# Audio tower on one core: transposed frames in one buffer in place of two, and a main loop of one block in place of two

## The chip, the cores and the metric

The kernel runs on one core of a Trainium2 chip. A core has five engines with their own instruction streams, which meet only at semaphores: TensorE (PE; its weight loads are listed as PEld), VectorE (DVE), ScalarE (ACT), GpSimd (POOL) and SyncE (SP), which here only issues DMAs. The metric is the device time of one execution in microseconds (us), the median of three runs.

## The reference

256 clips of 16,000 samples are cut into 32 frames of 512 samples, so there are 8,192 rows of 512 channels. Each row goes through a DCT, an attention layer over the 32 frames of its clip, and a layer of eight expert matrices, of which each row uses one.

```python
def reference(x, ...):
    h = _L0_tok_ref(x)                                  # einsum('bfh,kh->bfk', frames, D): an orthonormal DCT
    h = h + _L0_attn_ref(_layernorm(h, axis=-1), ...)   # 8 heads, and points whose distance enters the scores
    h = h + _L0_ffn_ref(_layernorm(h, axis=-1), W)      # expert chosen by channel 0 of the normed row
    return h
...
        logits_s = jnp.einsum('bhid,bhjd->bhij', q_s, k_s) * d ** (-0.5)
        pdist2 = qsq[..., :, None] + ksq[..., None, :] - 2.0 * dot
        logits = logits_s - pdist2 * pscale[None, :, None, None]
        attn = jax.nn.softmax(logits, axis=-1)
        out_s = jnp.einsum('bhij,bhjd->bhid', attn, v_s)
...
        for k in range(N_BINS):
            sel = (memf == k)[:, None].astype(x.dtype)
            out = out + sel * (xf @ W[k])
```

## The kernel before, in words

The first and longer part goes over 16 blocks of 512 rows, four tiles (t = 0 to 3) of 128 rows each. The second part goes over 71 tiles of rows sorted by expert. Every engine's program is written out by hand: what stands in a `body` runs in that order, and `wait_ge` on a semaphore holds an engine until another has come so far. All products are made of three matmuls per 128 channels (high x high, high x low, low x high parts of the numbers), so one product of a tile with 512 columns is 12 matmuls (`accumulate`, L1169).

In a block, PE does in this order:

- `features`: ten products of the block's transposed frames (`xt_h`, `xt_l`: "frames_t_high", "frames_t_low") with the query and key weights, into the banks `qk`. ACT copies them to SBUF.
- `transpose_frames`: the frames of the *next* block, folded by POOL (`fold_tile`), are transposed tile by tile into the banks `tr` ("transposed"). ACT copies them (`frames_high`), DVE subtracts (`frames_low`). They are written into the second of two buffers, `xt_h[b]`, `xt_l[b]`.
- `channels`: the DCT of a tile, left in a bank of `out_bank` for `project` to add to.
- `scores`: 256 small matmuls of 32 columns.
- `values`: four products of the frames with the value weight; ACT copies each to `v`.
- `attend`: a tile's probabilities times its values, into the pair of banks `tr_pair` or `sc_pair`. ACT and DVE split the result into high and low parts (`attended_low`, "attended_t_low").
- `project`: the output product of a tile, which waits for `attended_low`. DVE makes the new row from it (`h1_tile`).

Beside that DVE makes the softmax: `shift` (maximum and difference), ACT's exponent, `total` (sum and reciprocal), POOL's normalising (L515) and `spread` (four transposes into `prob_t`). SP loads the samples two blocks ahead and stores the rows; towards the end it loads the eight expert matrices, whose buffer lies over tiles of the first part, as these come free.

Because the buffers alternate, and with them the names in the instructions, the loops of PE, DVE and ACT hold two blocks, an even and an odd one; blocks 0 and 1 stand in front of the loop and 14 and 15 behind it. POOL's and SP's loops hold one block.

Of the kernel before, what the change touches and what calls it, by code (L numbers as in the profile page):

```python
# [112 lines left out]
def audio_tower(nc, x, ln_g, ln_b, wq, bq, wk, bk, wv, bv, wqp, bqp, wkp, bkp, wo, bo, pscale, w_ffn,  # L113
# [11 lines left out]
    with ctx:  # L125
# [13 lines left out]
        out_bank = [qk[0], qk[1], ro[0], ro[1]]  # L139

# [61 lines left out]
        xt_h0 = sb("frames_t_high0", [P, CC, BLOCK], f32r, part1)  # L202
        xt_l0 = sb("frames_t_low0", [P, CC, BLOCK], f32r, part1)
# [3 lines left out]
        kf = sb("k_features", [P, HEADS, BLOCK], f32, part1)  # L207
        v = sb("v", [P, T, C], f32, part1)
# [35 lines left out]
        xt_h1 = sb("frames_t_high1", [P, CC, BLOCK], f32r, part1)  # L244
        xt_l1 = sb("frames_t_low1", [P, CC, BLOCK], f32r, part1)
# [6 lines left out]
        xt_h, xt_l = (xt_h0, xt_h1), (xt_l0, xt_l1)  # L252
# [85 lines left out]
        def _(sp):  # L338
# [90 lines left out]
        def _(pool):  # L429
# [70 lines left out]
            def body(i, nxt, first, second):  # L500
                put_scales(i, first)
                if not first:
                    scatter_ids(i - 1, second)
                if nxt:
                    pool.wait_ge(scale_put, i + 1)
                    z_scale(i + 1)
                    for t in range(T):
                        fold_tile(i + 1, t, False)
                if first:
                    pool.wait_ge(wf_low, 4 * CC)  # L510
                    pool.memset(prob_t[:, :, :, :], 0.0).then_inc(prob_t_zero, 1)
                for t in range(T):
# [3 lines left out]
                                       ALU.mult).then_inc(normed, 1)  # L516
                if not first:
# [68 lines left out]
        def _(act):  # L586
# [60 lines left out]
            def frames_high(a, b, t):  # L647
                act.wait_ge(frames_t, a * T + t + 1)
                if t == 0 and not first_block(a) and not (isinstance(a, int) and a == 1):
                    act.wait_ge(wo_mm, T * (a - 1))  # L650
                act.activation(xt_h[b][:, :, t * P:(t + 1) * P], tr[t % 2].rearrange("p (c r) -> p c r", c=CC),  # L651
# [11 lines left out]
            for t in range(T):  # L663
                frames_high(0, 0, t)
# [43 lines left out]

            def expert_high(e):
# [4 lines left out]
            def body(i, b, nxt, first):  # L714
                point_features(i, 0, first)
                point_features(i, 1, first)
                for m in range(PAIRS):
                    for side in range(2):
# [6 lines left out]
                        if nxt and n >= T:  # L725
                            frames_high(i + 1, 1 - b, n - T)
# [5 lines left out]
                for t in range(T):  # L732
                    act.wait_ge(v_mm, i * T + t + 1)
# [727 lines left out]
```

## Time and profile before

| | |
|---|---|
| median of three runs | 1516.28 us (1512.19 to 1521.04) |
| profiled execution | 1522.09 us, span of the trace 1519.9 us |
| PE busy | 1344.4 us, 88% of the span |
| DVE, ACT, POOL busy | 49%, 31%, 29% |
| granted PE clock, mean | 0.946 of full speed |
| first part, blocks 1 to 15 | 157.5 us to some 1240 us, 68.7 to 75.7 us a block |

Busy time is the share in which an engine executes anything; matmuls are pipelined, so a busy PE is not necessarily a PE at its peak. The granted clock has two levels, 2.4 GHz (1.00) and 1.2 GHz (0.50), and a mean over a stretch says how much of it was at which. Idle time of PE stands in the trace beside the instruction that ended it, with the engine that released it; "issue" is idle time for which no semaphore answers.

### The profile page before, as it was taken

The numbers are of one execution on the slowest core, as the hardware profiler recorded it, in microseconds if no ns is written. First come the engines' busy times: TensorE is split into PE (matmuls) and PEld (weight loads), VectorE is DVE, ScalarE is ACT, GpSimd is POOL, SyncE is SP. The second block draws the span as 40 slices with busy tenths as digits, with TensorE's granted clock in tenths as the row PEclk, the third lists the DMA queues.
The fourth block names the chain that finished last, engine by engine and source line by source line (L and its number), as shares of the span: only waits on it lengthen the run. The fifth ranks groups of instructions, "written<-read, shape, count | busy, mean of one in ns | idle before, by whom it ended". The sixth has DMA issues, their size and how long they took to land. (4 is left out here: it accounts for less than half of the span.)

```text
span 1519.9 us, 31643 instructions
## 1 busy us (share of the span) xinstructions
PE 1344.4 (88%) x12062; PEld 1086.7 (72%) x12063; DVE 749.1 (49%) x1695; ACT 477.0 (31%) x821; POOL 438.4 (29%) x638
## 2 busy tenths in 40 slices
PE   3898988999899989998989898989999845999997
PEld 3677777777777777777777677767777734878876
DVE  5345463536263636445444445353635265656664
ACT  3442414142424242423324142414152340111111
POOL 3120313131313131312313031313132023556554
PEclk9789999899999999999999899999999986999999
DMA  9130504050403131322314050404011432444443
GB/s 200 44 47 9 69 23 56 22 56 30 49 29 49 40 39 42 36 52 27 61 21 73 9 69 11 68 16 62 29 23 43 146 111 77 157 144 152 157 148 103
DMA packets 52223, 98.77 MB, mean 65 GB/s; under 512 B 13886, under 2 KB 14270, under 8 KB 52106
## 3 DMA queue, kind: packets, MB, share of 16 engines
q1 hardware_dynamic: 34290, 60.18, 22.0%
q0 software_dynamic: 13712, 35.86, 7.6%
q10 hardware_dynamic: 4104, 0.93, 0.5%
q8 instruction: 103, 1.69, 0.5%
q14 instruction: 14, 0.11, 0.0%
HBM read 49.96 MB, written 35.82 MB: 56 GB/s over the span
## 5 line engine op out<-in xcount | busy, mean ns | idle before, releaser
L1169 PE MATMUL qk_out<-frames_t_high,wqk_high 128*128 128x512 f32 (+1 forms) x640 | 259.6, 406 | 4.4 <-issue 3.0
L1169 PE MATMUL qk_out<-frames_t_high,wqk_low 128*128 128x512 f32 (+1 forms) x640 | 253.8, 397 | 0.0
L1169 PE MATMUL qk_out<-frames_t_low,wqk_high 128*128 128x512 f32 (+1 forms) x640 | 253.1, 395 | 0.0
L1169 PE MATMUL row_out<-w_ffn_halves,z_t_high 128*128 x568 | 184.6, 406 | 4.6 <-DVE result L1125 2.1
L515 POOL TENSOR_TENSOR prob<-prob,prob_scale 128x256 f32<-128x256 f32 x64 | 39.6, 618 | 386.2 <-DVE prob_scale L925 386.2
L1169 PEld LDWEIGHTS qk_out<-frames_t_high,wqk_high 128*128 128x128 f32 (+1 forms) x640 | 117.8, 184 | 34.7 <-issue 5.0
L1169 PEld LDWEIGHTS qk_out<-frames_t_high,wqk_low 128*128 128x128 f32 (+1 forms) x640 | 117.7, 184 | 32.2
L1169 PEld LDWEIGHTS qk_out<-frames_t_low,wqk_high 128*128 128x128 f32 (+1 forms) x640 | 118.2, 185 | 28.8
L1169 PEld LDWEIGHTS row_out<-w_ffn_halves,z_t_high 128*128 128x128 f32 x568 | 103.3, 190 | 28.8 <-issue 9.6
L847 DVE TENSOR_TENSOR frames_t_low<-transposed,frames_t_high 128x512 fp32r<-128x512 f32 x64 | 44.2, 691 | 148.1 <-ACT frames_t_high L651 148.1
L938 DVE STREAM_TRANSPOSE prob_t<-prob 32x256 f32<-32x256 f32 x256 | 111.3, 435 | 3.1
L736 ACT ACTIVATE v<-row_out 128x512 f32<-128x512 f32 x64 | 38.3, 598 | 237.1 <-PE row_out L1169 237.1
L1169 PE MATMUL row_out<-w_ffn_halves,z_t_low 128*128 x284 | 112.3, 395 | 0.0
L701 ACT ACTIVATE k_features<-qk_out,bias_scalar 64x512 f32<-64x512 f32 x128 | 87.6, 684 | 75.6 <-PE qk_out L1169 72.8
L1169 PE MATMUL row_out<-wv_high,frames_t_high 128*128 128x512 f32 x256 | 110.1, 430 | 0.0
L760 ACT ACTIVATE z_t_high<-transposed 128x512 fp32r<-128x512 f32 x71 | 42.5, 599 | 214.6 <-PE transposed L1411 214.6
L701 ACT ACTIVATE q_features<-qk_out,bias_scalar 64x512 f32<-64x512 f32 x128 | 87.5, 684 | 68.4 <-PE qk_out L1169 66.8
L1169 PE MATMUL row_out<-wv_low,frames_t_high 128*128 128x512 f32 x256 | 107.5, 420 | 0.0
L1169 PE MATMUL row_out<-wv_high,frames_t_low 128*128 128x512 f32 x256 | 106.6, 416 | 0.0
L496 POOL DMA_INDIRECT row_table<-row_id,slot_index x64 | 66.6, 1041 | 126.2 <-DVE slot_index L999 104.2
L529 POOL TENSOR_SCALAR var_eps<-h 128x1 f32<-128x1 f32 x64 | 12.3, 192 | 312.2 <-DVE h L963 312.2
L823 DVE TENSOR_SCALAR centred<-centred,next_scales 128x512 f32<-128x512 f32 x64 | 42.1, 719 | 118.5 <-POOL next_scales L465 118.5
(206 smaller groups left out, 2643.3 us busy)
## 6 DMA issues: line engine op xcount, KB each, us to landing
h_rows<-h SPq DMA_DIRECT2D x64, 257.5 KB, 2.6
samples<-in_x SPq DMA_DIRECT2D x64, 128.0 KB
w_ffn_halves<-in_L_ffn_W SPq DMA_DIRECT2D x8, 1024.0 KB, 7.4
samples<-in_x SPq DMA_DIRECT2D x64, 120.0 KB
q_features<-v SPq DMA_DIRECT2D x66, 96.0 KB
k_features<-v SPq DMA_DIRECT2D x66, 96.0 KB
gathered<-h_rows,index_now POOLq DMA_INDIRECT x71, 3.4
out<-result,index_now POOLq DMA_INDIRECT x71, 2.9
```

Source lines behind the costliest of these rows:

```text
L496: pool.indirect_dma_start(out=table, out_offset=bass.IndirectOffsetOnAxis(ap=slot[:, t:t + 1], axis=0), in_=row_id[:, t:t + 1], in_offset= ...
L515: pool.tensor_tensor(pr, pr, rc[:, t, :].unsqueeze(2).to_broadcast([P, HEADS, FRAMES]), ALU.mult).then_inc(normed, 1)
L529: pool.tensor_scalar(var1[:, t:t + 1], h1[:, t, C + 1:C + 2], 1.0, EPS, ALU.mult, ALU.add).then_inc(var1_p, 1)
L701: act.activation(f[rows, 2 * m + j, :], qk[side][rows, :], ACT.Identity, scale=HD ** -0.5 if side == 0 else 1.0, bias=bias_s[rows, side * ...
L736: act.activation(v[:, t, :], ro[t % 2][:, :], ACT.Copy).then_inc(v_ev, 1)
L760: act.activation(z2t_h[:, k, :, :], tr[k].rearrange("p (c r) -> p c r", c=CC), ACT.Copy)\
L823: dve.tensor_scalar(xc[:, t, :], xc[:, t, :], nxt_scale[:, RS, t:t + 1], None, ALU.mult)\
L847: dve.tensor_tensor(xt_l[b][:, :, cols], tr[t % 2].rearrange("p (c r) -> p c r", c=CC), xt_h[b][:, :, cols], ALU.subtract).then_inc(xt_low, 1)
L938: last = dve.transpose(prob_t[q, t, :, at:at + 32], prob[q, t, :, :])
L1169: last = pe.matmul(out_ap, w, m, start=start and n == 1, stop=stop and n == 3 * len(pairs), skip_group_check=not (start and stop))
```

## The change

The transposed frames have one buffer. A tile of it is overwritten with the next block's frames as soon as its last reader in this block is through, so the transposes move out of the features: tiles 0 and 1 are transposed between the values of tiles 1 to 3, tiles 2 and 3 between the projects. Tiles 0 and 1 use the banks `tr`, tiles 2 and 3 the banks `qk`, which are also those of output tiles 0 and 1. `attend` uses the two pairs of banks the other way round. The loops of PE and DVE hold one block and run from block 2 to 14, ACT's from 1 to 14.

On ACT, DVE and POOL the steps are put in a matching order: ACT copies values later (three exponents first), DVE does `frames_low` between the softmax steps and between the output tiles, and `spread` of tile 3 behind the first two `attended_low`. POOL folds two tiles early and two behind the normalising, and scatters the row ids behind the first two folds. DVE scales the next block's rows before it works out the slots. SP loads expert 2 after the last scores in place of the last features, and expert 4 after `project` of tile 1 of the last block in place of the last scores.

```diff
+        frames_bank = [tr[0], tr[1], qk[0], qk[1]]
...
-            return (tr_pair, sc_pair)[t % 2][:, :, 0:CC * P // 2].rearrange("p two (c q) -> p two c q", c=CC)
+            return (sc_pair, tr_pair)[t % 2][:, :, 0:CC * P // 2].rearrange("p two (c q) -> p two c q", c=CC)
...
-            for e in (0, 1, 2):
+            for e in (0, 1):
                 load_expert(e)
             sp.wait_ge(scored, PAIRS * NBLOCK)
-            for e in (3, 4):
+            for e in (2, 3):
                 load_expert(e)
+            store_h1(NBLOCK - 1, 0)
+            sp.wait_ge(wo_mm, T * (NBLOCK - 1) + 2)
+            load_expert(4)
             sp.wait_ge(pv_mm, T * NBLOCK)
             load_expert(5)
...
@@ POOL, body
-                if not first:
-                    scatter_ids(i - 1, second)
                 if nxt:
                     pool.wait_ge(scale_put, i + 1)
                     z_scale(i + 1)
-                    for t in range(T):
+                    for t in range(2):
                         fold_tile(i + 1, t, False)
+                if not first:
+                    scatter_ids(i - 1, second)
...
+                if nxt:
+                    for t in range(2, T):
+                        fold_tile(i + 1, t, False)
...
@@ ACT, body
                 for t in range(T):
-                    act.wait_ge(v_mm, i * T + t + 1)
-                    if t == 0:
-                        act.wait_ge(points_in, PD * (i + 1))
-                    act.activation(v[:, t, :], ro[t % 2][:, :], ACT.Copy).then_inc(v_ev, 1)
-                    for e in ((0, 1), (2, 3), (), ())[t]:
-                        exponent(i, e)
+                    exponent(i, t)
+                    if t == 2:
+                        value(i, 0)
+                value(i, 1)
+                if nxt:
+                    frames_high(i + 1, 0)
+                value(i, 2)
+                if nxt:
+                    frames_high(i + 1, 1)
+                value(i, 3)
...
@@ DVE, body
                 total(i, 2)
                 spread(i, 1, first)
+                if nxt:
+                    frames_low(i + 1, 0)
                 total(i, 3)
                 spread(i, 2, first)
-                spread(i, 3, first)
+                if nxt:
+                    frames_low(i + 1, 1)
                 attended_low(i, 0)
                 attended_low(i, 1)
+                spread(i, 3, first)
                 h1_tile(i, 0, first)
...
@@ PE
             def transpose_frames(a, t, first):
                 pe.wait_ge(folded, 2 * (a * T + t + 1))
-                if t >= 2:
-                    pe.wait_ge(xt_low, a * T + t - 1)
-                elif not first:
+                if first and t >= 2:
+                    pe.wait_ge(wf_low, 2 * CC)
+                elif not first and t < 2:
                     pe.wait_ge(ot_low, T * (a - 1))
                     pe.wait_ge(xt_low, T * a)
+                elif not first:
+                    pe.wait_ge(h1_ready, T * (a - 1) + t - 1)
...
-                elif t == 1:
+                elif t == 0:
                     pe.wait_ge(shifted, T * (i + 1))
                 elif nxt:
-                    pe.wait_ge(xt_low, T * (i + 2))
+                    pe.wait_ge(xt_low, T * (i + 1) + 2)
...
-                channels(i, b, 0, first)
+                channels(i, 0, first)
                 scores(i, first)
-                for t in range(T):
-                    values(i, b, t, first)
+                channels(i, 1, first)
+                values(i, 0, first)
+                values(i, 1, first)
+                if nxt:
+                    transpose_frames(i + 1, 0, False)
+                values(i, 2, first)
+                if nxt:
+                    transpose_frames(i + 1, 1, False)
+                values(i, 3, first)
                 attend(i, 0, nxt)
                 attend(i, 1, nxt)
-                channels(i, b, 1, first)
+                channels(i, 2, first)
                 project(i, 0, first)
                 attend(i, 2, nxt)
-                channels(i, b, 2, first)
+                channels(i, 3, first)
                 project(i, 1, first)
+                if nxt:
+                    transpose_frames(i + 1, 2, False)
                 attend(i, 3, nxt)
                 project(i, 2, first)
-                channels(i, b, 3, first)
+                if nxt:
+                    transpose_frames(i + 1, 3, False)
                 project(i, 3, first)
...
-            with pe.Fori(1, NBLOCK // 2 - 1) as j:
-                body(2 * j, 0, True, False, False)
-                body(2 * j + 1, 1, True, False, False)
-            body(NBLOCK - 2, 0, True, False, False)
-            body(NBLOCK - 1, 1, False, False, False)
+            with pe.Fori(2, NBLOCK - 1) as i:
+                body(i, True, False, False)
+            body(NBLOCK - 1, False, False, False)
```

What this makes of the programs is seen at three places. The first is DVE in the middle of a block, between the softmax and the output tiles; L938 is a `spread` of one tile (x4) or two (x8), L943 `attended_low`. Before:

```order
L938 STREAM_TRANSPOSE prob_t<-prob 32x8x32 x4
L921 TENSOR_REDUCE prob_sum<-prob 128x8
L923 RECIPROCAL prob_scale<-prob_sum 128x8
L925 TENSOR_SCALAR prob_scale<-prob_scale,scales 128x8
L938 STREAM_TRANSPOSE prob_t<-prob 32x8x32 x8
L943 TENSOR_TENSOR attended_t_low<-transposed,attended_t_high 128x2x4x64
L943 TENSOR_TENSOR attended_t_low<-scores,attended_t_high 128x2x4x64
```

and now (L949 is `spread`, L858 `frames_low`, L954 `attended_low`):

```order
L949 STREAM_TRANSPOSE prob_t<-prob 32x8x32 x4
L858 TENSOR_TENSOR frames_t_low<-transposed,frames_t_high 128x4x128
L932 TENSOR_REDUCE prob_sum<-prob 128x8
L934 RECIPROCAL prob_scale<-prob_sum 128x8
L936 TENSOR_SCALAR prob_scale<-prob_scale,scales 128x8
L949 STREAM_TRANSPOSE prob_t<-prob 32x8x32 x4
L858 TENSOR_TENSOR frames_t_low<-transposed,frames_t_high 128x4x128
L954 TENSOR_TENSOR attended_t_low<-scores,attended_t_high 128x2x4x64
L954 TENSOR_TENSOR attended_t_low<-transposed,attended_t_high 128x2x4x64
L949 STREAM_TRANSPOSE prob_t<-prob 32x8x32 x4
```

The spread of tile 3 went behind the two `attended_low`, and `frames_low` of tiles 0 and 1 came in ahead of them. The second place is DVE at the end of a block, from the third output tile (`h<-row_out`) on. Before:

```order
L943 TENSOR_TENSOR attended_t_low<-scores,attended_t_high 128x2x4x64
L956 SCALAR_TENSOR_TENSOR h<-row_out,scales,out_bias 128x2x256
L960 BN_STATS stat<-h 128x6
L963 BN_AGGR h<-stat 128x2
L968 TENSOR_SCALAR channel<-h 128x1
L956 SCALAR_TENSOR_TENSOR h<-row_out,scales,out_bias 128x2x256
```

and now:

```order
L858 TENSOR_TENSOR frames_t_low<-qk_out,frames_t_high 128x4x128
L954 TENSOR_TENSOR attended_t_low<-transposed,attended_t_high 128x2x4x64
L979 TENSOR_SCALAR channel<-h 128x1
L965 REGISTER_ALU
L967 SCALAR_TENSOR_TENSOR h<-row_out,scales,out_bias 128x2x256
L971 BN_STATS stat<-h 128x6
L974 BN_AGGR h<-stat 128x2
L858 TENSOR_TENSOR frames_t_low<-qk_out,frames_t_high 128x4x128
L979 TENSOR_SCALAR channel<-h 128x1
```

`frames_low` of tiles 2 and 3 now stand here, one ahead of the last `attended_low` and one behind the third output tile. The third place is PE at its last transposes of a block. Before, they stand between the last product of the features and the first of `channels`:

```order
L1169 MATMUL qk_out<-frames_t_low,wqk_high 128x512
L1169 MATMUL qk_out<-frames_t_high,wqk_low 128x512
L1177 ISA
L1184 MATMUL transposed<-small,folded_tiles 128x128 x4
L1322 REGISTER_ALU
L1169 MATMUL qk_out<-dct_high,frames_t_high 128x256
L1169 MATMUL qk_out<-dct_low,frames_t_high 128x256
```

and now between the projects of tiles 2 and 3, with the next block's features behind those:

```order
L1182 MATMUL row_out<-wo_low,attended_t_high 128x512
L1182 MATMUL row_out<-wo_high,attended_t_low 128x512
L1191 ISA
L1200 MATMUL qk_out<-small,folded_tiles 128x128 x4
L1182 MATMUL row_out<-wo_high,attended_t_high 128x512
L1182 MATMUL row_out<-wo_low,attended_t_high 128x512
```

The transposes moved from the middle of the block to its end and write a bank of `qk` in place of one of `tr`.

## Rows read from the trace of the kernel before

**Rows 1.** Waits of PE, blocks 3 to 14: us in total, times, longest.

```profile
PE scores L1283 <- issue: 34.6, 17, 2.4
PE qk_out L1169 <- DVE attended_t_low L943: 29.2, 12, 2.5
PE transposed L1184 <- POOL folded_tiles L455: 7.5, 12, 0.6
PE qk_out L1169 <- issue: 3.0, 5, 0.6
```

**Rows 2.** Stretches: length, busy by engine (instructions), granted clock, DMA, GB/s.

```profile
301.05:1164.83 863.78, 789.49 (x8029) 637.03 (x8028) 414.30 (x1008) 297.75 (x528) 209.04 (x360) 0.96 0.25 40
1027.37:1096.17 68.80, 63.54 (x670) 51.52 (x669) 34.52 (x84) 24.86 (x44) 17.42 (x30) 1.00 0.28 43
```

**Rows 3.** Timeline of PE, scores and values of block 12: start, length [idle before].

```profile
986.34 1.30 PE L1283 MATMUL scores<-k_features,q_features 128*32 128x32 f32 x126
989.98 1.67 PE L1283 MATMUL scores<-k_features,q_features 128*32 128x32 f32 x128 [2.33 <-issue]
993.72 0.26 PE L1283 MATMUL scores<-k_features,q_features 128*32 128x32 f32 x2 [2.08 <-issue]
...
994.51 0.63 PE L1169 MATMUL row_out<-wv_low,frames_t_high 128*128 128x512 f32 x1
```

**Rows 4.** Timeline of PE in block 13, features to channels(1).

```profile
1057.60 0.60 PE L1184 MATMUL transposed<-small,folded_tiles 128*128 128x128 f32 x4
1057.95 0.37 PE L1169 MATMUL qk_out<-dct_high,frames_t_high 128*128 128x256 f32 x1
...
1065.08 0.40 PE L1169 MATMUL row_out<-wv_high,frames_t_high 128*128 128x512 f32 x1
...
1075.41 0.69 PE L1314 MATMUL transposed<-prob_t,v 64*64 64x64 f32 x32
...
1076.50 0.38 PE L1169 MATMUL qk_out<-dct_high,frames_t_high 128*128 128x256 f32 x1
```

**Rows 5.** DMA queues of 520.37:667.23 (two blocks), then 1360:1490 (second loop), and its stretch.

```profile
q8 instruction: 13, 0.21, 0.6%
...
q0 software_dynamic: 6145, 19.44, 47.2%
...
1360.00:1490.00 130.00, 128.62 (x626) 104.66 (x627) 78.79 (x156) 23.13 (x40) 77.43 (x78) 1.00 0.47 150
```

**Rows 6.** Timeline of DVE in block 13, scores to the first output tile.

```profile
1064.44 0.42 DVE L913 TENSOR_REDUCE score_max<-scores 128x8 f32<-128x256 f32 x1 [3.91 <-PE scores L1283]
...
1065.25 0.41 DVE L913 TENSOR_REDUCE score_max<-scores 128x8 f32<-128x256 f32 x1
...
1075.41 0.42 DVE L921 TENSOR_REDUCE prob_sum<-prob 128x8 f32<-128x256 f32 x1
...
1076.24 3.60 DVE L938 STREAM_TRANSPOSE prob_t<-prob 32x256 f32<-32x256 f32 x8
1079.87 0.69 DVE L943 TENSOR_TENSOR attended_t_low<-transposed,attended_t_high 128x512 fp32r<-128x512 f32 x1
...
1083.84 0.75 DVE L956 SCALAR_TENSOR_TENSOR h<-qk_out,scales,out_bias 128x512 f32<-128x512 f32 x1 [2.68 <-PE qk_out L1169]
...
1085.52 0.66 DVE L943 TENSOR_TENSOR attended_t_low<-transposed,attended_t_high 128x512 fp32r<-128x512 f32 x1
```

**Rows 7.** Costliest groups of the page: busy us, mean ns, idle before.

```profile
L847 DVE TENSOR_TENSOR frames_t_low<-transposed,frames_t_high 128x512 fp32r<-128x512 f32 x64 | 44.2, 691 | 148.1 <-ACT frames_t_high L651 148.1
...
L736 ACT ACTIVATE v<-row_out 128x512 f32<-128x512 f32 x64 | 38.3, 598 | 237.1 <-PE row_out L1169 237.1
```

**Rows 8.** Waits of PE over the whole span.

```profile
PE qk_out L1169 <- DVE attended_t_low L943: 38.6, 16, 2.5
...
PE transposed L1184 <- POOL folded_tiles L455: 13.2, 17, 2.5
```

**Rows 9.** DMA issues of the expert matrices: count, KB each, median us to landing.

```profile
w_ffn_halves<-in_L_ffn_W SPq DMA_DIRECT2D x8, 1024.0 KB, 7.4
```

More of the change, by code:

```diff
@@ L645, in folded_high, with frames_high @@
                     act.activation(wv_h[:, cc, :], ro[u % 2][:, :], ACT.Copy).then_inc(wf_high, 1)
[L647 removed]
+            def frames_high(a, t):
                 act.wait_ge(frames_t, a * T + t + 1)
[L649 to L651 removed]
+                act.activation(xt_h[:, :, t * P:(t + 1) * P], frames_bank[t][:, :].rearrange("p (c r) -> p c r", c=CC),
                                ACT.Copy).then_inc(xt_high, 1)
@@ L707, in exponent, with value @@
                 act.activation(prob[:, t, :, :], prob[:, t, :, :], ACT.Exp).then_inc(exped, 1)
+            def value(i, t):
+                act.wait_ge(v_mm, i * T + t + 1)
+                if t == 0:
+                    act.wait_ge(points_in, PD * (i + 1))
+                act.activation(v[:, t, :], ro[t % 2][:, :], ACT.Copy).then_inc(v_ev, 1)
             def expert_high(e):
@@ L712, in expert_high, with body @@
                 act.activation(we[:, at:at + EW], we_raw[:, e, 1, :], ACT.Copy).then_inc(we_high, 1)
-            def body(i, b, nxt, first):
+            def body(i, nxt, first):
                 point_features(i, 0, first)
@@ L859, in _ @@
             for t in range(T):
-                frames_low(0, 0, t)
+                frames_low(0, t)
             dve.wait_ge(bw_mm, 3)
@@ L1011, in expert_low, with body @@
                                   ALU.subtract).then_inc(we_low, 1)
-            def body(i, b, nxt, first, second):
+            def body(i, nxt, first, second):
                 if first:
@@ L1019, in body @@
                     value_weight_low()
+                if nxt:
+                    scale_rows(i + 1)
                 if not first:
                     slots(i - 1, second)
-                if nxt:
-                    scale_rows(i + 1)
-                    for t in range(T):
-                        frames_low(i + 1, 1 - b, t)
                 if first:
@@ L1028, in body @@
                 dve.wait_ge(scale_put, i + 1)
-                shift(i, 0, first)
-                shift(i, 1, first)
-                shift(i, 2, first)
+                for t in range(T):
+                    shift(i, t, first)
                 total(i, 0)
-                shift(i, 3, first)
                 total(i, 1)
@@ L1248, in output_bias, with features @@
                 last.then_inc(ob_mm, 1)
-            def features(i, b, s, side, first):
+            def features(i, s, side, first):
                 if first and s == 0:
@@ L1263, in features @@
                         [((wqk_h[:, side, cc, cols], wqk_l[:, side, cc, cols]),
-                          (xt_h[b][:, cc, :], xt_l[b][:, cc, :])) for cc in range(CC)])\
+                          (xt_h[:, cc, :], xt_l[:, cc, :])) for cc in range(CC)])\
                     .then_inc((q_mm, k_mm)[side], 1)
@@ L1285, in scores, with values @@
                     last.then_inc(scored, 1)
-            def values(i, b, t, first):
+            def values(i, t, first):
                 if t >= 2:
@@ L1317, in attend, with channels @@
                 last.then_inc(pv_mm, 1)
-            def channels(i, b, t, first):
+            def channels(i, t, first):
                 if t < 2:
@@ L1352, in rank, with body @@
                           start=False, stop=True).then_inc(rank_mm, 1)
-            def body(i, b, nxt, first, second):
+            def body(i, nxt, first, second):
                 n = 0
@@ L1358, in body @@
                     for side in range(2):
-                        features(i, b, s, side, first)
+                        features(i, s, side, first)
                         if n == 1 and not first:
@@ L1365, in body @@
                             folded_weight(3 * CC + n - 2)
-                        if nxt and n >= 6:
-                            transpose_frames(i + 1, n - 6, False)
                         n += 1
```

67 lines of the change are left out of this document (33 added, 34 removed).

## The prediction

> **What bounds the kernel now.** I read the waits of TensorE (PE) first, over blocks 3 to 14, the steady part of the loop. PE waited 34.6 + 29.2 + 7.5 + 3.0 = 74.3 us for four things [rows 1]. The busy times say how much of the 863.8 us that is: PE was busy for 789.5 us [rows 2], and 863.8 - 789.5 = 74.3, so these four waits are all of PE's idle time. No other engine is near: DVE was busy for 414 us of it. So PE is the bound, and a change here is worth what it takes out of PE's stretch.
>
> Block 13 shows what is left without waits: 68.8 us long, PE busy 63.54 us, granted clock 1.00 [rows 2]. Twelve such blocks would be busy for 762.5 us, not 789.5: the 27.0 us between are the same matmuls at the lower clock (mean 0.96). The row of scores in block 12 shows how it comes about: the stream stops twice for over 2 us, and the value products behind it start with matmuls of 0.63 us [rows 3], where the same product takes 0.40 us in block 13 [rows 4]. The reader is to see that PE was idle before it was slow.
>
> The largest wait, 34.6 us in 17 pieces, is put down to "issue": no engine released it. Rows 3 show its rhythm: 126, 128 and 2 score matmuls, each with a weight load, so 256 instructions between stops. The queue of instruction fetches fits: two blocks of the loop made 13 fetches in 0.21 MB, 16 KB each [rows 5]. So 16 KB hold 256 instructions; the score matmuls use that up in under 2 us, and PE waits for the next piece. The second loop of the program shows the opposite: 626 matmuls and 627 loads in 130 us, by the code passes of 8 tiles x 16 matmuls = 256 instructions, and the only queue that moved anything was that of the row transfers: not one instruction fetch [rows 5]. A loop of that length is held on the chip and run again; a loop of two blocks, 2 x (670 + 669) = 2,678 instructions [rows 2], is fetched anew on every pass.
>
> **The loop of one block.** After the change PE's loop has 1,339 matmuls and loads and some register instructions, between the 256 that are held and the 2,678 that are not. Bounds: if it is held, the fetch stalls of 34.6 us and the 3.0 us at the branch go in all passes but the first; if not, they stay and the branch is taken twice as often. I take held. 1,339 / 256 is 5.2 pieces, so it lies in six or seven, and with one fetched ahead it needs seven or eight. What holds the short loop (two pieces and one ahead) has three or four; sizes that double from four to the twelve or thirteen that would hold the long loop have only eight between them, and eight are enough. I put that at six to one.
>
> The Trainium skill (Runtime: NRT & Kernel Launch, section on instruction fetch mechanics) has a rule against this change: a taken branch whose target lies outside the current two pages forces a fetch before the engine goes on, so unrolled code is preferred. By it 13 branches in place of 6 would stall and the result would be the first rival below. The same section gives PE a store of 2,048 instructions, and by that figure the loop of one block fits and the sum below stands. The trace agrees with the second: the short loop branches back without a fetch.
>
> **The new order.** I follow one block from the end of scores (0), with durations of block 13: transposes take 0.35 us per tile; the last 45 value matmuls take 1075.41 - 1065.08 = 10.33 us, so the 12 of a tile 2.75; a pair of attends 1.1 us [rows 4]. Project has the shape of values, 2.75 us, channels half its columns, about 1.5. PE then has: channels(1) to 1.5, values 0 and 1 to 7.0, transposes 0 to 7.35, values 2 to 10.1, transposes 1 to 10.45, values 3 to 13.2, attend 0 and 1 to 14.3, channels(2) to 15.8, and project 0 is next.
> DVE in the same time, in its new order [rows 6]: four shifts of 0.8 (3.3), totals of 0.83 and spreads of 1.8 (total 0, 1, spread 0, total 2, spread 1: 9.4), frames_low 0 of 0.7 [rows 7] (10.1), total 3, spread 2 (12.7), frames_low 1 (13.4). Its input, ACT's copy of tile 1, is done at about 11.5 (0.6 us, behind the copy of values 2 [rows 7]). Attend 1 needs frames_low 1 (it writes that bank) and comes at 13.75: DVE is ahead by 0.3. ACT copies attended 0 at about 14.0 to 14.6, attended_low 0 is done at 15.4 and project 0 comes at 15.8: the 2.4 us wait is gone, since spread 3 now stands behind attended_low and not ahead of it. Before, 3.6 us of two spreads ended just as attended_low began [rows 6].
>
> At the end of the block DVE must write frames_low 3 before the features of the next block may start (one buffer). From the end of project 2: h(2) with its statistics 1.7, frames_low 3 0.7, hand-over 0.2, 2.6 in all, while PE has transposes 3 and project 3, 0.35 + 2.75 = 3.1. So the slack is 0.5 us, where it was a whole stage. Transposes 2 and 3 write the banks of h(0) and h(1), which are read 3 us before. The folds for tiles 2 and 3 are queued on POOL behind the four normalisings and have over 8 us. The wait of 7.5 us for folds goes: transposes no longer stand in the features, where the fold had just ended, but some 15 us later.
>
> Three hand-overs with 0.3 to 0.5 us of slack may leak. Unknown; nothing below, above the 0.6 us that the branch costs today [rows 1]; I take 0.3 us per block.
>
> **Sum.** Blocks 3 to 14: 12 x (63.54 + 0.3) = 766.1 in place of 863.8: -97.7 (74.3 of waits + 27.0 of clock - 3.6). Blocks 0, 1, 2 and 15 run unrolled or on the first pass and keep their fetch stalls. They lose the project wait, 38.6 - 29.2 = 9.4 us, and the fold wait: 2.5 in block 0 (the longest) and 0.6 in 1 and 2 [rows 1, 8]. For the clock I count 2.2 us: 27.0 us over 12 blocks and two places is 1.1 per place, twice. That is -15.3. At the end, expert weights 2 and 4 are loaded later, so those of 4 to 7 move while the last ids are scattered; bounds: 0, and one landing of 7.4 us [rows 9]; I take +2, since three of four loads stood there before. Loads 0 to 3 lie beside the last block. Setup: the four transposes there wait for folds as before: 0.
> -97.7 - 15.3 + 2 = -111.0. The profiled execution took 1522.1 us (span 1519.9), 0.4% over the median of 1516.3. The forecast is 1411 for such an execution and 1516.3 - 111.0 = 1405 for the median.
>
> **The rivals.** (1) The loop of one block is not held, so the change does not do what it is laid out for. Then 34.6 us stay, the branch costs 0.6 in 12 blocks in place of 0.3 (+3.6), and half of the slow clock stays (13.5): 1405 + 51.7 = 1457; with one stop of 2 us per block and no slow clock 1433, with two in each and all of it 1485. For it speaks that every fetch of the long loop is repeated; against it, that the short loop is not fetched at all. 0.13.
> (2) The three close hand-overs do not hold: each leaks 0.5 to 1 us and the clock falls once per block (1.1): some 3 us in 14 blocks, 1405 + 42 = 1447 (1437 to 1463). For it: slack of 0.3 to 0.5 us at the end of long chains. Against it: the sums above do not overrun at any. 0.08.
> (3) Slower: the features of a block wait for frames_low 3, because DVE reaches it late behind h(2) in each block, and the clock falls behind the wait. It decides from 111 / 14 = 7.9 us per block, so a delay of 6.8 us plus 1.1; at 7 us it gives 1405 + 14 x 8.1 = 1518, and 8 us 1532. Against it: only h(2) and a small operation stand ahead of it. 0.03.
>
> **How the numbers follow.** The forecast has 0.76, with a range of its own of 1390 (no leak, no cost at the end, a few us more in blocks 0 and 2, the spread of runs) to 1424 (all leaks at their upper bound, 7 us at the end). To leave out no more than 2 in 10 the range takes in most of the second case and the lower part of the first: 1390 to 1450. About 0.5%, 7.6 us, is what a measurement of this kernel can tell from no change: (1) and (2) are faster too, so faster 0.96, same 0.01 (the third near its turning point), slower 0.03.
>
> **What would show it.** Right: instruction fetches in the first passes and then none until the last block, no "issue" wait at the scores in blocks 3 to 14, blocks of about 64 us at a granted clock of 1.00, no wait of project for attended_low. Wrong: 6 or 7 fetches per block (rival 1); PE waiting at the features for frames_low, at attend for frames_low 1, or at project (2, 3); a clock that falls though PE does not wait, against which I have only blocks 13 and 14.

## The result, and the profile after the change

The changed kernel takes 1492.65 us (median of four, 1491.41 to 1500.88) against 1516.47 us for the kernel before beside it: a ratio of 0.9854 (0.9808 to 0.99). That is 23.8 us, where 111 had been forecast, and outside the range. The profiled execution took 1492.04 us, its span 1490.2 us.

The waits of PE in blocks 3 to 14 (us in total, times, longest) answer to [rows 1]:

```profile
PE scores L1299 <- issue: 51.9, 24, 8.5
PE scores L1299 <- ACT k_features L703: 4.5, 12, 0.4
```

Three of the four waits of before are gone: none of project for `attended_t_low` (29.2 us before), none for folds (7.5), none at the branch (3.0). But the "issue" wait at the scores, which was to go, grew from 34.6 to 51.9 us.

The stretches of blocks 3 to 14, of block 3 and of block 14, with the columns of [rows 2]:

```profile
296.82:1137.59 840.77, 783.82 (x8030) 641.93 (x8028) 420.97 (x1009) 298.15 (x528) 207.96 (x360) 0.96 0.22 40
296.82:371.18 74.36, 65.45 (x670) 53.83 (x669) 35.12 (x85) 24.84 (x44) 17.34 (x30) 0.93 0.22 39
1071.00:1137.59 66.59, 64.03 (x671) 52.23 (x669) 35.15 (x85) 24.85 (x44) 17.33 (x30) 1.00 0.12 28
```

The twelve blocks take 840.8 us where 766.1 were forecast (863.8 before). Block 3 is 7.8 us longer than block 14 with the same 670 matmuls, so the cost falls over the run: the stops at the scores are 11.1, 9.0 and 8.5 us in blocks 1, 2 and 3 and 2.1 us in block 14.

The instruction fetches are not the cause. The DMA queues of the stretch 300 to 1130 are two, and neither is that of instructions, which stands in [rows 5] with 13 fetches for two blocks:

```profile
q1 hardware_dynamic: 19391, 32.81, 22.5%
q0 software_dynamic: 1536, 0.03, 0.1%
```

The timeline of PE in block 3 shows another rhythm than [rows 3]:

```profile
326.80 1.87 PE L1299 MATMUL scores<-k_features,q_features 128*32 128x32 f32 x193 [0.37 <-ACT k_features L703]
337.22 1.10 PE L1299 MATMUL scores<-k_features,q_features 128*32 128x32 f32 x63 [8.54 <-issue]
338.25 0.58 PE L1182 MATMUL qk_out<-dct_high,frames_t_high 128*128 128x256 f32 x1
```

The same in block 4:

```profile
401.17 1.25 PE L1299 MATMUL scores<-k_features,q_features 128*32 128x32 f32 x120 [0.37 <-ACT k_features L703]
403.75 0.68 PE L1299 MATMUL scores<-k_features,q_features 128*32 128x32 f32 x24 [1.33 <-issue]
408.88 1.75 PE L1299 MATMUL scores<-k_features,q_features 128*32 128x32 f32 x112 [4.46 <-issue]
```

The stop comes after 193 matmuls in block 3, after 120 and 144 in block 4, after 99 and 153 in block 14: at no fixed place in the program. Before, the even blocks of the loop stopped after 126 and 254 matmuls, 256 instructions apart (block 8 only after 254), and the odd ones after 208: fixed places. Behind the stop the matmuls run at the lower clock again (0.58 us and then 0.41, where 0.28 is the length of the same product ahead of the scores; the granted clock is 0.93 over block 3 and 1.00 over block 14).

What else the change put there stands on POOL. In block 3, first the last fold and the first and last of four scatter DMAs after the change, then those DMAs, and the start of the scores, in block 3 of the kernel before:

```profile
318.06 0.74 POOL L456 TENSOR_TENSOR folded_tiles<-centred 128x256 f32<-128x256 f32 x1
...
319.98 1.08 POOL L497 DMA_INDIRECT row_table<-row_id,slot_index  x1 [1.02 <-DVE slot_index L1010]
...
323.92 0.96 POOL L497 DMA_INDIRECT row_table<-row_id,slot_index  x1 [0.30 <-issue]
```

```profile
311.73 1.09 POOL L496 DMA_INDIRECT row_table<-row_id,slot_index  x1 [7.29 <-DVE slot_index L999]
...
315.65 0.96 POOL L496 DMA_INDIRECT row_table<-row_id,slot_index  x1 [0.30 <-issue]
```

```profile
333.22 0.89 PE L1283 MATMUL scores<-k_features,q_features 128*32 128x32 f32 x80
```

The scatter of the row ids, 4 x 128 words of 4 bytes, ended on POOL 16.6 us ahead of the scores before (316.61 and 333.22) and ends 1.9 us ahead of them now (324.88 and 326.80). Block 0, which has no scatter ahead of it, has only its fetch stop of 2 us; block 15, whose scatter still stands early, stops for 5.5 us as it did for 4.7 before, with fetches beside the expert loads.

### The profile page after: what moved, and what is told of

Its sections match the earlier page's. It is cut to its first block and busy times, and to the rows that moved or that the text cites. A ratio compares the mean times of both kernels' runs of the same rounds, so it can differ in the third digit from the quotient of the medians.

```text
span 1490.2 us, 31827 instructions
## 1 busy us (share of the span) xinstructions
PE 1330.2 (89%) x12062; PEld 1087.3 (73%) x12063; DVE 756.2 (51%) x1695; ACT 477.8 (32%) x821; POOL 436.8 (29%) x638
## 5 line engine op out<-in xcount | busy, mean ns | idle before, releaser
L1182 PE MATMUL qk_out<-frames_t_high,wqk_high 128*128 128x512 f32 (+1 forms) x640 | 254.6, 398 | 1.4 <-DVE wqk_low L845 1.4
L924 DVE TENSOR_REDUCE score_max<-scores 128x8 f32<-128x256 f32 x64 | 26.6, 416 | 265.2 <-PE scores L1299 265.2
L1299 PE MATMUL scores<-k_features,q_features 128*32 128x32 f32 x4096 | 54.4, 211 | 85.0 <-issue 79.3
L1182 PEld LDWEIGHTS row_out<-w_ffn_halves,z_t_high 128*128 128x128 f32 x568 | 103.4, 190 | 29.2 <-issue 9.8
L1299 PEld LDWEIGHTS scores<-k_features,q_features 128*32 128x32 f32 x4096 | 48.9, 122 | 91.6 <-issue 90.9
L949 DVE STREAM_TRANSPOSE prob_t<-prob 32x256 f32<-32x256 f32 x256 | 111.3, 435 | 2.7
L1182 PE MATMUL row_out<-wv_high,frames_t_high 128*128 128x512 f32 x256 | 105.1, 410 | 0.0
L1182 PE MATMUL row_out<-wv_low,frames_t_high 128*128 128x512 f32 x256 | 101.6, 397 | 0.0
L1182 PE MATMUL row_out<-wv_high,frames_t_low 128*128 128x512 f32 x256 | 101.3, 396 | 0.0
L533 POOL TENSOR_SCALAR var_eps<-h 128x1 f32<-128x1 f32 x64 | 12.2, 190 | 273.7 <-DVE h L974 273.7
```

Of the source, the lines that this page charges most:

```text
L533: pool.tensor_scalar(var1[:, t:t + 1], h1[:, t, C + 1:C + 2], 1.0, EPS, ALU.mult, ALU.add).then_inc(var1_p, 1)
L924: dve.tensor_reduce(mx[:, t, :], s, XA, ALU.max).then_inc(max_d, 1)
L949: last = dve.transpose(prob_t[q, t, :, at:at + 32], prob[q, t, :, :])
L1182: last = pe.matmul(out_ap, w, m, start=start and n == 1, stop=stop and n == 3 * len(pairs), skip_group_check=not (start and stop))
L1299: last = pe.matmul(sc[t // 2][32 * c:32 * c + 32, t % 2, hd, :], qf[:, hd, cols], kf[:, hd, cols], start=True, stop=True)
```

## Experiments

Theory S says that the scatter, moved close to the scores, stops PE in them. Its rivals: D, PE stops after a long dense stretch; L, the loop of one block delivers its instructions too slowly.

**The scatter back at its old place** (e1), **left out** (e2), **behind the scores** (e4). The edit of e1; e4 puts the two lines of `scatter_ids` behind the last folds instead and leaves DVE alone, e2 replaces the indirect DMAs with copies.

```diff
 POOL         put_scales(i, first)
+                if not first:
+                    scatter_ids(i - 1, second)
...
-                if not first:
-                    scatter_ids(i - 1, second)
 DVE
-                if nxt:
-                    scale_rows(i + 1)
                 if not first:
                     slots(i - 1, second)
+                if nxt:
+                    scale_rows(i + 1)
```

> The changed kernel with one part undone: the scatter of the row ids goes back to the start of POOL's body, and DVE works out the slots before it scales the rows, as in the kernel before. All else stays, the loop of one block too. Theory S (the four indirect DMAs that now end 2 us ahead of the scores stop PE in them): the scores of blocks 2 to 14 run without a stop, 2.8 us in place of 5.5 to 12.5, the clock stays at 1.00 there, a block takes about 63 us in place of 66.6 to 74.8, and the time is 1492 - 13 x 7.2 - 8 (block 1) = about 1390. Theory D (the features now run 30 us with no pause, and PE stops after such a stretch whatever the others do) and theory L (a loop of one block gives its instructions too slowly for 256 score matmuls in 3 us): the stops stay, 51.9 us in the window from 300 to 1130, and the time is 1492 within 5.

> The changed kernel without the indirect DMAs of the blocks: POOL copies the ids within the chip at the same place instead, and only those of the last block are scattered, so that most rows are missing in the output and the stage after the blocks does other work; what counts is where block 15 ends (1211 us in the changed kernel). Theory S: no stop at the scores of blocks 1 to 14 other than fetches of 2 us in blocks 1 and 2, block 15 ends at about 1211 - 13 x 7.2 - 8 = 1110. Theories D and L: the stops stay, block 15 ends at 1205 to 1215. A fourth way, that POOL's order and not its DMAs matters, gives the same as D and L.

> The changed kernel with the scatter behind the last folds on POOL, so that it falls beside the attended products and projections, some 15 to 20 us behind the scores. Theory S: the scores run without a stop in blocks 3 to 14; the 128 attended matmuls of a block, short ones too, may stop in their place for up to what the scores lost (2 to 11 us per block). If the stop belongs to the scores alone, nothing stops and a block takes about 63 us. Theories D and L: the scores stop as in the changed kernel, 51.9 us in 300 to 1130.

e1 takes 1398.28 us (1396.54 to 1401.43), 0.9193 (0.9143 to 0.9242) of the kernel before. The only wait of PE in its blocks 3 to 14, their stretch and block 13, the scores of block 3 and the last scatter ahead of them:

```profile
PE scores L1299 <- ACT k_features L703: 4.5, 12, 0.4
```

```profile
282.76:1043.35 760.59, 756.12 (x8029) 618.99 (x8028) 411.15 (x1009) 298.44 (x528) 208.13 (x360) 1.00 0.28 44
916.59:979.97 63.38, 63.01 (x670) 51.58 (x669) 34.26 (x85) 24.87 (x44) 17.34 (x30) 1.00 0.31 45
```

```profile
297.83 0.95 POOL L497 DMA_INDIRECT row_table<-row_id,slot_index  x1 [0.30 <-issue]
312.75 2.43 PE L1299 MATMUL scores<-k_features,q_features 128*32 128x32 f32 x256 [0.37 <-ACT k_features L703]
```

256 score matmuls in 2.43 us without a break, the clock at 1.00 throughout, blocks 4 to 14 63.38 us each. In e2 block 15 ends at 1111.9 us (1110 expected) and blocks 3 to 14 take 760.8 us. In e4 they take 760.7 us, and the attended matmuls don't stop in place of the scores; e4 as a whole took 1410.5 us in its one execution, 12.2 us over e1, of which 6.3 us are a wait of PE for `attended_t_low` in block 1. S stands; D and L fall, since e1 keeps the dense features and the loop, and so does POOL's order as a cause of its own, since e2 keeps that.

**The loop alone** (e3: e1 with two blocks in PE's loop) **and the scatter alone** (e10: the kernel before with only the scatter and the slots moved).

```diff
 e3
-            with pe.Fori(2, NBLOCK - 1) as i:
-                body(i, True, False, False)
+            with pe.Fori(1, NBLOCK // 2 - 1) as j:
+                body(2 * j, True, False, False)
+                body(2 * j + 1, True, False, False)
+            body(NBLOCK - 2, True, False, False)
```

> The first of these kernels with two blocks in PE's loop again (6 passes, then block 14 by itself), so that the buffers, the order and the place of the scatter are one thing and the length of the loop another. If fetches of 16 KB stop the scores: 6 or 7 per block again, 2 to 4.5 us of stops per block at the scores (34.6 us in 12 blocks before) with slow clock behind some of them, 50 to 70 us over the first of these kernels. If the loop of one block is no gain, the two times agree within 8 us.

> The kernel before with one part of the change alone: the scatter behind the folds on POOL, and the slots behind the scaling on DVE; two transposed buffers, the loop of two blocks and the old order of PE stay. If the place of the scatter costs by itself: the scores of blocks 3 to 14 stop for 34.6 us of fetches and 2 to 6 us per block more, 60 to 105 us in all, and with slow clock behind it the kernel is 30 to 90 us slower than before. If the stops need the new order too: 34.6 us of stops and the time of before within 8 us.

e3 takes 1448.88 us, a ratio of 0.9515 (0.9463 to 0.9567): 50.6 us over e1. Its waits in blocks 3 to 14, and the queue of fetches there (packets, MB, share):

```profile
PE scores L1299 <- issue: 31.5, 16, 3.6
PE scores L1299 <- ACT k_features L703: 4.2, 11, 0.4
PE qk_out L1182 <- issue: 2.4, 5, 0.5
```

```profile
q8 instruction: 75, 1.23, 0.6%
```

With the longer loop the fetches are back, six per block, and with them nearly the 34.6 us of [rows 1]. So that wait of before was fetches, as the prediction had it, and the loop of one block is what removes it.

e10 takes 1600.82 us (1595.14 to 1606.92), 1.0511 (1.0459 to 1.0563) of the kernel before: the scatter at its new place costs 75 us by itself, without a new order or a single buffer. Its waits in blocks 3 to 14, then block 3 (last scatter DMA, scores):

```profile
PE scores L1284 <- issue: 84.0, 36, 10.6
PE qk_out L1170 <- DVE attended_t_low L943: 28.9, 12, 2.5
```

```profile
344.50 0.96 POOL L496 DMA_INDIRECT row_table<-row_id,slot_index  x1 [0.30 <-issue]
345.83 1.73 PE L1284 MATMUL scores<-k_features,q_features 128*32 128x32 f32 x174
358.17 1.46 PE L1284 MATMUL scores<-k_features,q_features 128*32 128x32 f32 x82 [10.61 <-issue]
```

The stops grew by 49.4 us, to 84.0, and the old wait of project is untouched.

**How close, and which writes.** e8 puts the scatter between the scales and the folds. e5, e6 and e12 send the ids of blocks 1 to 14 to another buffer with `STEP` = 1, 128 or 16 words between them; e7 uses plain DMAs for the same words; e9 shifts the buckets.

```diff
 e5, e6, e12
-                        out=table, out_offset=bass.IndirectOffsetOnAxis(ap=slot[:, t:t + 1], axis=0),
+                        out=table if real else beside,
+                        out_offset=bass.IndirectOffsetOnAxis(ap=(slot if real else apart)[:, t:t + 1], axis=0),
 e7
+                        pool.dma_start(beside[t * P:(t + 1) * P, :], row_id[:, t:t + 1]).then_inc(scattered_p, 16)
 e9
-BUCKET = ROWS
+BUCKET = ROWS + 2 * P
```

> The changed kernel with the scatter between the scales and the first two folds on POOL, so some 2 to 3 us earlier than it stands now (6.8 to 1.9 us ahead of the scores), the output whole. If the scatter leaves work behind that must run off before the scores: the stops shrink by about as much per block, 51.9 us in blocks 3 to 14 to 20 to 30 us. If it needs only to be out of the way when the scores begin: the stops go altogether. If the place hardly matters as long as it is in the same half of the features: 45 to 55 us.

> The changed kernel, its scatter at the same place, but in blocks 1 to 14 the 512 ids of a block go to 512 neighbouring words of another buffer in place of their buckets (rows are missing in the output; what counts is the scores in the window from 300 to 1130, where the changed kernel stops for 51.9 us). If it is the number of 4-byte pieces that stops PE, or the indirect form: 45 to 60 us of stops again. If it is that neighbouring words hold one another up in memory: at least as long, up to the 9 to 11 us of the first blocks in every block, 100 to 130 us.

> As the dense one, with the 512 words 512 bytes apart. If the number of pieces or the indirect form is what counts: the same stops as in the dense one, within 10 us. If neighbouring words hold one another up: no stops, or under 10 us in the window, and a block of 63.4 us.

> As the two with another buffer, the 512 words 64 bytes apart, between the 4 bytes that cost 29.0 us of stops in the window from 300 to 1130 and the 512 bytes that cost none in the loop. If only words in the same 64 bytes hold one another up: none in blocks 3 to 14, 63.4 us per block. If a wider neighbourhood counts: stops between 5 and 29 us.

> The changed kernel with plain DMAs of the same 4 x 128 words of 4 bytes on the same queue engine at the same place (to neighbouring words of another buffer; rows are missing in the output). If the indirect form stops PE: no stops at the scores in blocks 3 to 14, 63.4 us per block. If it is any small writes: stops as in the dense one.

> The changed kernel with its scatter where it is, the output whole, but each expert's bucket in the row table 256 rows longer, so that the eight buckets no longer begin 32,768 bytes apart but 33,792. If the stops are longest in the first blocks (11.1, 9.0, 8.5 us) because the eight write positions then stand at the same offset in eight buckets of 32 KB: they fall to the 2 to 4 us of the late blocks, the window from 300 to 1130 goes from 51.9 to 25 to 35 us. If only the words that are neighbours within a bucket count: 51.9 us within 8, and the same fall over the run.

Stops at the scores in blocks 3 to 14, first e8, then e5, then e7 and e9, each from that kernel's waits of PE:

```profile
PE scores L1300 <- issue: 35.2, 20, 6.9
```

```profile
PE scores L1308 <- issue: 29.0, 32, 3.1
```

```profile
PE scores L1304 <- issue: 3.2, 8, 0.8
```

```profile
PE scores L1299 <- issue: 21.6, 27, 2.8
```

e6 and e12 have no such row; the only wait of PE in their blocks 3 to 14, the same in both, is

```profile
PE scores L1308 <- ACT k_features L712: 4.5, 12, 0.4
```

With the words 512 or 64 bytes apart nothing stops, the twelve blocks take 760.8 and 760.9 us. So neither the number of pieces nor the indirect form is enough; of the distances tried, only 4 bytes makes PE stop (29.0 us). That is less than either figure expected for e5 (45 to 60 and 100 to 130). Plain DMAs of the same neighbouring words (e7) cost only 3.2 us of stops and 10 us of time (770.9), but in block 3 the last of them ends 5.0 us ahead of the scores, against 2.1 us in e5, so the form and the distance in time are not told apart. In e9 blocks 1, 2 and 3 stop for 3.6, 3.5 and 1.6 us in place of 11.1, 9.0 and 8.5 (blocks 1 and 2 have fetch stops of 2.2 and 1.9 us even in e2, without a scatter). That fits the expectation that write positions at the same offset in eight buckets of 32 KB are the dear ones, though the 21.6 us are less than the 25 to 35 it named. Why e9's stops rise again later (4.5 us in block 13) stays open. e9 keeps the scatter's place and the whole output and took 1441.4 us, e8 1469.7, one execution each.

e8 brought the scatter forward by less than I had expected: in block 3 its last DMA ends 3.8 us ahead of the scores (318.86 and 322.62) in place of 1.9. The stops shrank by (51.9 - 35.2) / 12 = 1.4 us per block, nearly as much, though not to the 20 to 30 us expected. Something is left behind that must run off, and the end of the stop tells how long it takes:

```profile
317.90 0.96 POOL L497 DMA_INDIRECT row_table<-row_id,slot_index  x1 [0.30 <-issue]
322.62 0.95 PE L1300 MATMUL scores<-k_features,q_features 128*32 128x32 f32 x89 [0.37 <-ACT k_features L704]
324.21 1.25 PE L1300 MATMUL scores<-k_features,q_features 128*32 128x32 f32 x102 [0.64 <-issue]
332.37 1.12 PE L1300 MATMUL scores<-k_features,q_features 128*32 128x32 f32 x65 [6.91 <-issue]
```

PE goes on at 332.37, 13.5 us after the last scatter DMA ends on POOL. In block 3 of the changed kernel it is 337.22 - 324.88 = 12.3 us, in e10 358.17 - 345.46 = 12.7 us. What the scatter leaves behind lasts 12 to 14 us there, wherever the scores stand; in e1 the scores begin 312.75 - 298.78 = 14.0 us behind the last scatter DMA, in the kernel before 16.6. It gets shorter over the run, as the stops do: in block 14 the last stop ends 6.3 us behind the scatter in the changed kernel and 6.6 us in e8. The DMA queues do not show what it is: in block 3 of the changed kernel the scatter's packets are through by 327, and from 327 to 339, the whole of the stop, no queue moves a packet.

**What is held up.** e11 puts channels 1 between the halves of the scores, e13 gives POOL and ACT 64 small operations each while the scores run, e14 replaces the 256 score matmuls by four large ones, e15 is e1 with the scores issued twice.

```diff
 e11
-                scores(i, first)
+                scores(i, first, 0)
                 channels(i, 1, first)
+                scores(i, first, 1)
 e13
+                    for n in range(64):
+                        pool.memset(small_pool[:, n, :], 0.0)
...
+                    for n in range(64):
+                        act.activation(small_act[:, n, :], minus_half[:, 0:2], ACT.Copy)
 e14
+                for t in range(T):
+                    pe.matmul(sc[t // 2][:, t % 2, :, :], qf[:, 0, t * P:(t + 1) * P],
+                              kf[:, :, t * P:t * P + 32], start=True, stop=True).then_inc(scored, 1)
 e15
+                for again in range(2):
```

> The changed kernel with channels 1 between the two halves of the scores: the burst of 256 small matmuls is cut in two, 1.4 us of long matmuls between. If PE stops because the burst comes faster than something that was filled up by the scatter can take it: a pause drains it and the stops shrink by 1 to 1.5 us per block, 51.9 to about 35 us. If PE stands still until the writes of the scatter are done, whatever it has to issue: the sum stays at 50 to 55 us, and channels 1 stops as well.

> The changed kernel with 64 small operations more on each of two engines that are idle while the scores run: on POOL 64 memsets of 128 x 2 right behind the scatter, on ACT 64 copies of 128 x 2 behind the last features (nothing needs their results; they delay the exponents of the scores by a few us). PE stops at the scores for 2 to 9 us per block as in the changed kernel. If the writes hold up something that all engines share: the small operations of ACT and POOL stop for the same stretch as the scores, with gaps of over 1 us that begin and end with PE's. If the hold-up is PE's own: they run on at 0.05 to 0.3 us apiece while PE stands still.

> The changed kernel with its scatter where it is, but in place of the 256 small score matmuls four products of 128 x 256 (other values, so the output isn't that of the reference; the work behind the scores has the same shapes). If PE must stand still until the writes of the scatter are done, whatever it has to issue: it stops for 2 to 9 us at these products or at channels 1 and the values behind them, 40 to 52 us in the window from 300 to 1130. If the stop needs the burst of 512 short instructions in under 3 us: no stop, blocks of 62 to 64 us, the clock at 1.00.

> The kernel with the scatter early, in which the scores run without a stop, with the 256 score matmuls issued twice in a row (the same values), 1,024 short instructions in a burst; the loop has 1,851 then. If a burst fills something up by its length alone: a stop in the second half of it. If it takes the scatter's writes as well: 2.4 us more per block and no stop, blocks of 65.7 us. If 1,851 instructions are more than the loop can hold: fetches in every pass, stops of 2 us at 256 instructions apart.

e11 (1491.0 us) decides little: 39.7 us at the scores and 3.7 at channels in 300 to 1130, between the two expectations, though it shows that long matmuls can be stopped too. e13 is clear. PE, then ACT, in its block 3:

```profile
331.93 1.51 PE L1306 MATMUL scores<-k_features,q_features 128*32 128x32 f32 x152 [0.37 <-ACT k_features L707]
342.14 1.90 PE L1306 MATMUL scores<-k_features,q_features 128*32 128x32 f32 x104 [8.71 <-issue]
```

```profile
331.60 3.19 ACT L744 ACTIVATE small_act<-minus_half 128x2 f32<-128x2 f32 x33
342.12 3.14 ACT L744 ACTIVATE small_act<-minus_half 128x2 f32<-128x2 f32 x31 [7.33 <-issue]
```

ACT, which has nothing to do with the scores or with DRAM there, runs on for 1.35 us after PE has stopped (333.44), stands still from 334.79 on and goes on at 342.12, PE at 342.14. Of ACT's nine gaps of over 1 us in blocks 3 to 14, eight end within 0.04 us of one of PE's. (POOL's operations were through by 331.78, ahead of it.) Block 15 of e13 shows that a fetch is another thing. Its stop, after 231 matmuls as in e2 without a scatter, is PE's alone; PE, then ACT:

```profile
1180.29 2.21 PE L1306 MATMUL scores<-k_features,q_features 128*32 128x32 f32 x231
1188.03 0.58 PE L1306 MATMUL scores<-k_features,q_features 128*32 128x32 f32 x25 [5.53 <-issue]
```

```profile
1180.21 6.09 ACT L744 ACTIVATE small_act<-minus_half 128x2 f32<-128x2 f32 x64
```

ACT's 64 operations run through it without a break. So the stop behind the scatter is one hold-up for both engines, not PE's own. And e14 shows that it needs the burst: with four large products in place of 256 small ones and the scatter as close as before, no block of the loop stops at all. Its only wait of PE in blocks 3 to 14, and their stretch:

```profile
PE scores L1295 <- ACT k_features L703: 4.5, 12, 0.4
```

```profile
266.32:1019.28 752.96, 748.49 (x5053) 608.87 (x5052) 420.93 (x1009) 298.47 (x528) 207.98 (x360) 1.00 0.25 44
```

e15 did not answer its question, because its loop of 1,339 + 512 = 1,851 matmuls and loads is no longer held. Its stops in blocks 3 to 14 and the queue of fetches:

```profile
PE scores L1300 <- issue: 74.3, 36, 2.7
```

```profile
q8 instruction: 119, 1.95, 0.9%
```

Three stops in each block, 128 matmuls apart, are fetches; none is left over that length alone would have to explain.

## Why the prediction was wrong

- **What bounds the kernel.** Right: PE, and the 34.6 us at the scores were instruction fetches. e3 brings them back by the loop's length alone.
- **"I take held."** Right: no fetch of PE in the loop's 13 passes but the first. Rival 1, the loop not held, did not occur. Its price, 51.7 us, is near what e3 measures (50.6), but the parts agree less well: e3 has 33.9 us of stops in blocks 3 to 14, where 38.2 was counted, and 777.1 - 756.1 = 21.0 us of slow clock, where 13.5 was. The rule of the Trainium skill (Runtime: NRT & Kernel Launch, section on instruction fetch mechanics) that was weighed there, that a taken branch to a target outside the current two pages stalls, is not what the loop shows. The short loop, in which the prediction saw a sign against the rule, could not decide it: its 256 instructions fill one piece of 16 KB, so its branch stays within two of them.
- **The new order.** Right at the places that the prediction walked through. The waits for `attended_t_low` and for folds are gone, features, attend and project wait for no `frames_low`, and rivals 2 and 3 did not occur. The leak came elsewhere, 0.37 us per block where the scores wait for ACT's `k_features`; I had taken 0.3.
- **The step that failed** is the same part of the text by what it left out: it follows the block "from the end of scores", and on POOL it prices only the folds. The scatter stands in the diff as a moved line, four DMAs, and got no price at all. So the term "74.3 of waits + 27.0 of clock" lost in its place 51.9 us of new stops and 783.8 - 756.1 = 27.7 us of slow clock, against e1, in blocks 3 to 14. With the scatter alone at its old place the same term comes out as 863.8 - 760.6 = 103.2, where 97.7 was forecast (PE is busy for 63.01 us in a block of e1, where I had taken 63.54).
- **Other blocks and the end.** Blocks 0, 1, 2 and 15 gained 6.2 us (15.3 forecast), because blocks 1 and 2 carry the dearest stops; in e1 they gain 19.3. The stretch behind block 15 is 279.0 us (279.4 before): 0 where I took +2. In sum 23.0 + 6.2 + 0.4 = 29.6 of the 29.7 us between the spans 1519.9 and 1490.2.
- **What would show it wrong** named fetches and three waits. It had no line for an "issue" wait without fetches, which is what the runs show; that an "issue" wait can have two causes was not considered.

So the change is two changes. One, the loop of one block with its order, is worth 120 us (e1 against the kernel before). The other, the scatter's place, takes 94 us of that back (1492.65 - 1398.28), and 75 us when made alone. e1 beats both kernels.

## What to carry to other kernels

A small DMA that is moved has to be priced by what runs in the 15 us after it, even if no instruction waits for it: scattered words of 4 bytes that fall beside one another can hold up engines that never touch DRAM, above all a burst of short instructions. An "issue" wait at fixed places 256 instructions apart, with a fetch beside it, went away here with a shorter loop; one at wandering places with no fetch has another cause, and the transfers that end shortly before it are the first thing to move or to leave out. A wait that shrinks over a run of equal blocks can be a sign that addresses count, as e9 suggests here. All of it was seen in traced executions (see the last point below).

## What the runs showed of the hardware that was not expected

- Writes of 512 words of 4 bytes in one block held up PE and ACT together until 12 to 14 us after the last of four DMAs had ended on POOL (block 3); at a distance of 64 bytes between the words they held up nothing.
- PE's loop is held at 1,339 matmuls and loads and not at 1,851. The Trainium skill (Runtime: NRT & Kernel Launch, section on instruction fetch mechanics) gives PE a store of 2,048 instructions; the measurement puts the limit for a loop below that, if only matmuls and loads are counted.
- What links the writes to the engines is open. The Trainium skill (NOTIFIC — the notification-queue block, section "Overflow: three behaviours, one of which stalls the engine") says that the block which writes the engines' trace records to memory holds engines back rather than lose a record inside it, and its section "Constraints, capacities, measured rates" puts what it can hold at the order of 500 records. That would fit a hold-up that engines share and that takes a burst just behind small writes to memory, but no run here shows that block or how full it was. Every execution on record was traced, so whether an untraced one would stop as well was not measured.
